# The attention's one-hot from four comparisons with a per-partition scalar instead of one comparison of two tensors

## The chip, the cores and the metric

The kernel runs on one core of one Trainium2 chip. The metric is the device time of one execution in microseconds (us), smaller being better. Engines are named as the profile names them: PE is TensorE (PEld its weight loads), DVE is VectorE, ACT is ScalarE, POOL is GpSimd, SP is SyncE.

## The reference, cut to what matters

Four graph layers run one after the other over 12500 nodes and 200000 edges, each followed by a residual sum and a layer norm. The change lies in the second, which is two graph attentions of four heads:

```python
def gat_layer(x, src, dst, ew, W, att_l, att_r, b):
    n = x.shape[0]
    h = (x @ W).reshape(n, HEADS, HID)
    a_l = jnp.einsum('nhc,hc->nh', h, att_l)
    a_r = jnp.einsum('nhc,hc->nh', h, att_r)
    e = jax.nn.leaky_relu(a_l[src] + a_r[dst], SLOPE) * ew[:, None]
    m = jax.ops.segment_max(e, dst, num_segments=n)
    m = jnp.where(jnp.isfinite(m), m, 0.0)
    ex = jnp.exp(e - m[dst])
    s = jax.ops.segment_sum(ex, dst, num_segments=n)
    alpha = ex / (s[dst] + 1e-16)
    out = jax.ops.segment_sum(h[src] * alpha[:, :, None], dst, num_segments=n)
    return out.reshape(n, HEADS * HID) + b
h = gat_layer(x, src, dst, edge_weight, W1, att_l1, att_r1, b1)
logits = gat_layer(h, src, dst, edge_weight, W2, att_l2, att_r2, b2)
```

## The kernel before

The edges are first sorted by node and padded, so that each chunk of 128 edges belongs to one tile of 128 nodes. There are C = 1664 chunks. Each layer then has an edge stage, which walks over all chunks, and a node stage over the 98 tiles of nodes. The two attentions are two runs of `build_gat`, with buffers named ga and gb. The layers around them are `build_max_edges` (mx), `build_mlp_edges` (ml) and `build_gcn_edges` (gc).

An attention stage works in units of U = 4 chunks, so there are 416 units, and 16 units (GS) make one turn of each engine's loop. Eight units (BU) make a batch, for which the softmax scans are done together. Every engine runs the same loop over units, in the order in which its `unit` function is written, and semaphores tie them together. For unit n:

- POOL (line 976) issues four indirect DMAs that gather the rows of 128 source nodes each into `rows[s]`. It waits for the indices (`idx_ready`) and for the sums of unit n-16, which used the same buffer (`summed`).
- DVE copies the indices eight units ahead (`take_index`, line 1012), and makes the one-hot `hot_b` three units ahead (`make_hot`, line 1019): for each edge, a row of 128 zeros with a one in the place of its destination in the tile. `m_dst[:, chunk, 2]` holds that place for each of the chunk's 128 edges, one per partition, and `iota1_f` holds 1 to 128 in each partition.
- PE transposes the one-hot (line 1227), ACT copies it (line 1179), PE reads with it the destinations' part of the logits (line 1236), and DVE sums and adds it to the part that was gathered (`add_ends`, lines 1026 and 1032). Line 1032 is the place where DVE waits for the gather of unit n to land.
- One and a half batches later (LAG = 12 units) DVE multiplies the gathered rows with the weights of the edges (`weigh`, line 1112), ACT widens the one-hot to float32 (line 1191) and PE sums the edges of each node by a matmul (line 1285). Two units after that DVE adds the four results to `acc` (`add`, line 1133).
- On five units of each batch DVE also takes a step of the softmax chain (`early` and `late`: lines 1053 to 1101), which passes to and fro with PE.

Within a unit DVE's order is: chain step, `add` of unit n-14, chain step, `weigh` of unit n-12, `take_index` on every fourth unit, `make_hot` of unit n+3, `add_ends` of unit n.

The graph convolution (`build_gcn_edges`) makes its one-hot another way, at line 1580: one `tensor_scalar` for each chunk, that compares `iota1_f` with one per-partition scalar and multiplies by another.

Of the kernel before, what the change touches and what calls it, by code (L numbers as in the profile page):

```python
# [15 lines left out]
ALU = mybir.AluOpType  # L16
# [7 lines left out]
P = 128  # L24
# [25 lines left out]
U = 4  # L50
# [6 lines left out]
def wait_again(eng, sem, value):  # L57

    if not (isinstance(value, int) and value <= 0):
        eng.wait_ge(sem, value)  # L60
# [62 lines left out]
def spread(ap, n):  # L123

    return ap.unsqueeze(2).broadcast_to([ap.shape[0], ap.shape[1], n])


def repeat(ap, n):

    return ap.unsqueeze(1).broadcast_to([ap.shape[0], n, ap.shape[1]])  # L130
# [766 lines left out]
def build_gat(nc, T, X, name):  # L897


    with ExitStack() as ctx:  # L900
# [8 lines left out]
        def sb(n, shape, dt=F32):  # L909
            return ctx.enter_context(nc.sbuf_tensor(f"{name}_{n}", shape, dt))  # L910
# [5 lines left out]
        hot_b = [sb(f"hot_b{k}", [P, U, P], BF16) for k in range(GS)]  # L916
# [32 lines left out]
        def chunk(i, s):  # L949
            return i * (GS * U) + s * U  # L950
# [15 lines left out]
        with nc.Block() as block:  # L966
# [37 lines left out]
            def _(dve):  # L1004
# [11 lines left out]

                def make_hot(i, s):
                    wait_again(dve, summed, i * GS + (s + 1 - GS))
                    nc.vector.tensor_tensor(hot_b[s][:, :, :], repeat(T.iota1_f[:, :], U),
                                            spread(T.m_dst[:, bass.ds(chunk(i, s), U), 2], P), ALU.is_equal)\  # L1020
                        .then_inc(hot_ready, 1)

                def add_ends(i, s):

# [91 lines left out]
                def add(i, s):  # L1116
# [4 lines left out]
                    for j in range(U):  # L1121
                        wait_again(dve, added, i * (GS * U) + (U * s + j))
                        acc = T.acc[:, bass.ds(tiles[j] * ROW, ROW)]
                        if j == 0 and s % BU == 0:
# [9 lines left out]
                            .then_inc(added, 1)  # L1134

                make_hot(0, 0)
                make_hot(0, 1)
                make_hot(0, 2)
                link_n = [0]

# [1081 lines left out]
```

## Time and profile before

| what | us |
|---|---|
| median of 3 runs | 17318.75 (17306.3 to 17319.9) |
| the profiled execution | 17317.43 |
| its span (first to last instruction) | 17315.5 |
| attention ga: first to last gather issued | 7437 to 9640 |
| attention gb: first to last gather issued | 9803 to 11993 |
| busy over the span: PE, DVE, POOL | 11704.7, 11631.3, 11635.0 |

The profiled execution lies 1.3 us below the median, so a sum made against it holds for the median as well. The two attention stages take some 4390 us of the time, a quarter. In a row of a group of instructions, the numbers behind the bar are the busy time and the mean duration of one, and then the idle time of the engine just before them with what ended it. "issue" is time in which the engine waited for nothing that the profile shows.

### The profile page before, as it was taken

What the parts mean: (1) busy time and instruction counts of PE and PEld (TensorE: products, weight loads), DVE (VectorE), ACT (ScalarE), POOL (GpSimd) and SP (SyncE); (2) the same over time, 40 slices, a digit from 0 to 9 for tenths busy, and PEclk for the clock granted to TensorE, in tenths of its full rate; (3) what the DMA queues carried; (4) which work ended last, traced back from release to release, by engine and by line L of the source; (5) the groups of instructions that cost most, each with busy time, mean ns of one, the idle gap of its engine ahead of it and who ended that gap; (6) DMA issues with size and microseconds to landing.
All of it is one profiled execution on the core that took longest, in us unless ns stands there. A gap on an engine that the chain in (4) does not pass through costs nothing. (4 is left out here: it accounts for less than half of the span.)

```text
span 17315.5 us, 300248 instructions
## 1 busy us (share of the span) xinstructions
PE 11704.7 (68%) x63207; PEld 9137.0 (53%) x63208; DVE 11631.3 (67%) x33998; ACT 3603.4 (21%) x9389; POOL 11635.0 (67%) x11616
## 2 busy tenths in 40 slices
PE   4777777777756666555555455554599999766665
PEld 2455555555535555444444444444488888533333
DVE  6877787877756666456666466666777777644445
ACT  0011121111111111122222222222344444300000
POOL 0177777777767777367777577775566666577776
PEclk9955555555567777655555555555799999755555
DMA  6033336000063333422222322223333333422223
GB/s 284 29 101 101 101 102 60 2 2 2 2 58 77 77 77 77 71 58 53 54 53 53 47 54 54 54 54 52 83 85 85 85 85 85 83 52 52 52 52 63
DMA packets 1351437, 1155.02 MB, mean 67 GB/s; under 512 B 549127, under 2 KB 1178695, under 8 KB 1337338
## 3 DMA queue, kind: packets, MB, share of 16 engines
q0 software_dynamic: 366272, 661.64, 17.9%
q1 hardware_dynamic: 931005, 483.17, 10.6%
q10 hardware_dynamic: 53792, 6.82, 0.8%
q14 instruction: 322, 2.64, 0.1%
q8 instruction: 46, 0.75, 0.0%
HBM read 871.26 MB, written 285.88 MB: 67 GB/s over the span
## 5 line engine op out<-in xcount | busy, mean ns | idle before, releaser
L512 POOL DMA_INDIRECT s_rec_src<-pls_rec,pls_slot x1563 | 1580.2, 1011 | 1237.1 <-ACT pls_rec L524 761.6
L1353 POOL DMA_INDIRECT ml_rows<-s_h2row,ml_idx x1664 | 1607.6, 966 | 972.0 <-DVE ml_idx L1372 573.9
L976 POOL DMA_INDIRECT ga_rows<-s_hrow,ga_idx x1664 | 1694.8, 1018 | 516.7 <-issue 465.6
L790 POOL DMA_INDIRECT mx_rows<-s_xpad,mx_idx x1664 | 1628.1, 978 | 605.8 <-issue 436.3
L976 POOL DMA_INDIRECT gb_rows<-s_hrow,gb_idx x1664 | 1682.2, 1011 | 515.7 <-issue 441.2
L1549 POOL DMA_INDIRECT gc_rows<-s_h3row,gc_idx x1664 | 1597.2, 960 | 559.4 <-issue 472.6
L512 POOL DMA_INDIRECT s_rec_dst<-pld_rec,pld_slot x1563 | 1571.9, 1006 | 496.3 <-issue 377.5
L1595 PE MATMUL gc_ps<-gc_rows,gc_hot 128*128 128x128 f32 x3328 | 1277.2, 497 | 872.2 <-DMA gc_rows<-s_h3row,gc_idx 469.9
L1595 PEld LDWEIGHTS gc_ps<-gc_rows,gc_hot 128*128 128x128 f32 x3328 | 832.0, 312 | 1317.3 <-DMA gc_rows<-s_h3row,gc_idx 897.7
L622 PE MATMUL pls_ps_at<-pls_table,pls_lo_hot_t 128*128 128x98 f32 x3126 | 1037.7, 448 | 457.6 <-ACT pls_table L530 456.6
L622 PE MATMUL pld_ps_at<-pld_table,pld_lo_hot_t 128*128 128x98 f32 x3126 | 1030.8, 446 | 462.5 <-ACT pld_table L530 461.1
L1285 PE MATMUL gb_ps<-gb_rows,gb_hot 128*128 128x132 f32 x3328 | 831.7, 427 | 486.1 <-DVE gb_rows L1112 302.6
L1285 PE MATMUL ga_ps<-ga_rows,ga_hot 128*128 128x132 f32 x3328 | 828.4, 425 | 481.5 <-DVE ga_rows L1112 300.2
L863 PE MATMUL mx_ps_x<-ident,mx_rows 128*128 128x128 f32 x1664 | 554.4, 382 | 844.4 <-DMA mx_rows<-s_xpad,mx_idx 838.5
L622 PEld LDWEIGHTS pls_ps_at<-pls_table,pls_lo_hot_t 128*128 128x128 f32 x3126 | 794.1, 312 | 543.0 <-ACT pls_table L530 540.3
L622 PEld LDWEIGHTS pld_ps_at<-pld_table,pld_lo_hot_t 128*128 128x128 f32 x3126 | 787.7, 310 | 547.7 <-ACT pld_table L530 544.7
L1285 PEld LDWEIGHTS gb_ps<-gb_rows,gb_hot 128*128 128x128 f32 x3328 | 718.2, 315 | 552.6 <-issue 255.0
L1285 PEld LDWEIGHTS ga_ps<-ga_rows,ga_hot 128*128 128x128 f32 x3328 | 715.0, 313 | 547.5 <-issue 241.2
L863 PEld LDWEIGHTS mx_ps_x<-ident,mx_rows 128*128 128x128 f32 x1664 | 291.7, 179 | 1081.8 <-DMA mx_rows<-s_xpad,mx_idx 1061.8
L1499 PE MATMUL ml_ps_f<-w,ml_hid 128*128 128x128 f32 x6656 | 853.5, 281 | 0.8 <-ACT ml_hid L1454 0.8
L1406 DVE TENSOR_TENSOR acc<-acc,ml_ps_s 128x128 f32 x1664 | 477.6, 287 | 505.2 <-PE ml_ps_s L1507 314.6
L1490 PE MATMUL ml_ps_h<-ml_sin,w 128*128 128x512 f32 x1664 | 805.2, 606 | 0.7 <-ACT ml_sin L1448 0.7
(437 smaller groups left out, 29072.9 us busy)
## 6 DMA issues: line engine op xcount, KB each, us to landing
s_rec_src<-hist_zeros SPq DMA_DIRECT2D x104, 1056.0 KB, 25.1
ml_attr<-s_rec_src SPq DMA_DIRECT2D x416, 256.0 KB
pls_rec<-in_edge_attr_dram SPq DMA_DIRECT2D x390, 256.0 KB
mx_reset<-s_reset_src SPq DMA_DIRECT2D x416, 128.0 KB, 3.0
mx_rows<-s_xpad,mx_idx POOLq DMA_INDIRECT x1664, 2.5
ga_rows<-s_hrow,ga_idx POOLq DMA_INDIRECT x1664, 2.6
gb_rows<-s_hrow,gb_idx POOLq DMA_INDIRECT x1664, 2.6
ml_rows<-s_h2row,ml_idx POOLq DMA_INDIRECT x1664, 2.5
```

Of the source, the lines that this page charges most:

```text
L512: pool.indirect_dma_start(target[:, :], bass.IndirectOffsetOnAxis(ap=slot[g][:, j:j + 1], axis=0), rec[g][:, j, :], None).then_inc(T.moves ...
L622: nc.tensor.matmul(ps_at[k][:, j * NT:(j + 1) * NT], lo_hot_t[k][:, j * P:(j + 1) * P], table[j % 2][:, :], start=True, stop=True).then_in ...
L790: pool.indirect_dma_start(rows[g][:, j, :], None, X.xpad[:, :], bass.IndirectOffsetOnAxis(ap=idx[g][:, j:j + 1], axis=0))\
L863: ins = nc.tensor.transpose(ps_x[g % 2][:, j * P:(j + 1) * P], rows[g][:, j, :], T.ident[:, :])
L976: pool.indirect_dma_start(rows[s][:, j * HEADS:(j + 1) * HEADS, :].rearrange("p h c -> p (h c)"), None, X.hrow[:, :], bass.IndirectOffsetO ...
L1285: ins = nc.tensor.matmul(ps[s % 2][j // 2][:, (j % 2) * ROW:(j % 2 + 1) * ROW], hot[s % 2][:, j, :], rows[s][:, j * HEADS:(j + 1) * HEADS, ...
L1353: pool.indirect_dma_start(rows[g][:, j, :], None, X.h2row[:, :], bass.IndirectOffsetOnAxis(ap=idx[g][:, j:j + 1], axis=0))\
L1406: nc.vector.tensor_tensor(to, to, ps_s[:, j * D:(j + 1) * D], ALU.add).then_inc(added, 1)
L1490: nc.tensor.matmul(ps_h[h][:, :], T.w1[:, h * P:(h + 1) * P], sin[:, :], start=True, stop=True)\
L1499: ins = nc.tensor.matmul(part, hid[h][:, j * P:(j + 1) * P], T.w2[:, h, :], start=(h == 0), stop=(h == 1))
L1549: pool.indirect_dma_start(rows[g][:, j, :], None, X.h3row[:, :], bass.IndirectOffsetOnAxis(ap=idx[g][:, j:j + 1], axis=0))\
L1595: ins = nc.tensor.matmul(ps[g % 2][:, j * D:(j + 1) * D], hot[g % 2][:, j, :], rows[g][:, j, :], start=True, stop=True)
```

## The change

In `make_hot` the single `tensor_tensor`, which compared the row of 1 to 128, repeated four times, with the four chunks' places, each spread over 128 columns, becomes four `tensor_scalar`, each of which compares the row with one value per partition. The result, its type (bf16) and its place stay the same, and the semaphore `hot_ready` is raised by the last of the four. Everything below line 1019 moves down by one line.

```diff
                 def make_hot(i, s):
                     wait_again(dve, summed, i * GS + (s + 1 - GS))
-                    nc.vector.tensor_tensor(hot_b[s][:, :, :], repeat(T.iota1_f[:, :], U),
-                                            spread(T.m_dst[:, bass.ds(chunk(i, s), U), 2], P), ALU.is_equal)\
-                        .then_inc(hot_ready, 1)
+                    for j in range(U):
+                        ins = nc.vector.tensor_scalar(hot_b[s][:, j, :], T.iota1_f[:, :], T.m_dst[:, bass.ds(chunk(i, s) + j, 1), 2],
+                                                      None, ALU.is_equal)
+                    ins.then_inc(hot_ready, 1)
```

On DVE, in the loop of the stage ga, a unit without a chain step behind its `weigh` reads before (ISA and REGISTER_ALU are the sequencer's work on registers, for the places that depend on the loop's counter):

```order
L1112 TENSOR_TENSOR ga_rows<-ga_rows,ga_ex 128x16x32
L60 REGISTER_ALU
L1019 ISA
L1019 TENSOR_TENSOR ga_hot_b<-iota_f,m_dst 128x512
L1025 REGISTER_ALU
L1026 TENSOR_REDUCE ga_dst_end<-ga_ps_a 128x16
L1032 TENSOR_TENSOR ga_z<-ga_rows,ga_dst_end 128x4x4
```

and now:

```order
L1113 TENSOR_TENSOR ga_rows<-ga_rows,ga_ex 128x16x32
L60 REGISTER_ALU
L1020 ISA
L1020 TENSOR_SCALAR ga_hot_b<-iota_f,m_dst 128x128
L1020 ISA
L1020 TENSOR_SCALAR ga_hot_b<-iota_f,m_dst 128x128
L1020 ISA
L1020 TENSOR_SCALAR ga_hot_b<-iota_f,m_dst 128x128
L1020 ISA
L1020 TENSOR_SCALAR ga_hot_b<-iota_f,m_dst 128x128
L1026 REGISTER_ALU
L1027 TENSOR_REDUCE ga_dst_end<-ga_ps_a 128x16
```

One comparison of 512 columns has become four of 128 columns, each with register work of its own; the multiplication before them and the steps behind them keep their order.

Ahead of the loop, where the one-hots of the first three units are made, DVE reads before:

```order
L1012 CAST ga_idx<-m_dst 128x16 x2
L1015 MEMSET acc 128x12936
L1019 TENSOR_TENSOR ga_hot_b<-iota_f,m_dst 128x512 x3
L1146 CAST ga_ar_parts<-ar 128x98x4
L1147 TENSOR_TENSOR ga_ar_left<-ar,ga_ar_parts 128x392
```

and now:

```order
L1012 CAST ga_idx<-m_dst 128x16 x2
L1015 MEMSET acc 128x12936
L1020 TENSOR_SCALAR ga_hot_b<-iota_f,m_dst 128x128 x12
L1147 CAST ga_ar_parts<-ar 128x98x4
L1148 TENSOR_TENSOR ga_ar_left<-ar,ga_ar_parts 128x392
```

Three comparisons have become twelve, in the same place. No instruction of another engine changes or moves.

## Rows read from the trace of the kernel before

**Rows 1.** The page's costliest groups: POOL's gathers in the three stages.

```profile
L976 POOL DMA_INDIRECT ga_rows<-s_hrow,ga_idx x1664 | 1694.8, 1018 | 516.7 <-issue 465.6
L976 POOL DMA_INDIRECT gb_rows<-s_hrow,gb_idx x1664 | 1682.2, 1011 | 515.7 <-issue 441.2
L1549 POOL DMA_INDIRECT gc_rows<-s_h3row,gc_idx x1664 | 1597.2, 960 | 559.4 <-issue 472.6
```

**Rows 2.** Busy time of each engine in stretches of ga and gb.

```profile
8000.00:9000.00 1000.00, 581.66 (x3366) 492.05 (x3367) 650.68 (x2044) 245.34 (x616) 768.35 (x761) 0.55 0.24 53
...
11000.00:11900.00 900.00, 530.05 (x3077) 449.02 (x3077) 591.51 (x1857) 224.55 (x563) 690.53 (x688) 0.55 0.24 54
```

**Rows 3.** Waits, 8000 to 9000 us, gb's from 11000 to 11900: total, times, longest.

```profile
POOL ga_rows L976 <- issue: 214.5, 704, 0.3
...
DVE ga_z L1032 <- DMA ga_rows<-s_hrow,ga_idx: 101.7, 75, 3.6
...
POOL ga_rows L976 <- PE ga_ps L1285: 17.4, 57, 0.3
...
DVE gb_z L1032 <- DMA gb_rows<-s_hrow,gb_idx: 78.3, 52, 2.5
```

**Rows 4.** The line of the gathers: durations in ns, least, median, most.

```profile
L976 POOL DMA_INDIRECT ga_rows<-s_hrow,ga_idx x1664: 951/958/14142, 7436.9 to 9640.0; - x185
L976 POOL DMA_INDIRECT gb_rows<-s_hrow,gb_idx x1664: 951/958/14156, 9803.0 to 11992.5; - x185
```

**Rows 5.** Timeline of ga, POOL, then DVE: start, duration (us), what.

```profile
8643.50 0.96 POOL L976 DMA_INDIRECT ga_rows<-s_hrow,ga_idx  x1 [0.30 <-issue]
8644.76 1.35 POOL L976 DMA_INDIRECT ga_rows<-s_hrow,ga_idx  x1 [0.31 <-issue]
...
8654.40 1.08 POOL L976 DMA_INDIRECT ga_rows<-s_hrow,ga_idx  x1 [0.30 <-issue]
...
8644.60 0.68 DVE L1019 TENSOR_TENSOR ga_hot_b<-iota_f,m_dst 128x512 bf16<-128x512 f32 x1
8645.20 0.20 DVE L1026 TENSOR_REDUCE ga_dst_end<-ga_ps_a 128x16 f32<-128x48 f32 x1
...
8653.96 0.68 DVE L1112 TENSOR_TENSOR ga_rows<-ga_rows,ga_ex 128x512 f32<-128x512 f32 x1
```

**Rows 6.** Timeline, two units in which DVE waits for the gather; POOL, then DVE.

```profile
8628.35 0.95 POOL L976 DMA_INDIRECT ga_rows<-s_hrow,ga_idx  x1 [0.30 <-issue]
...
8626.00 0.19 DVE L1032 TENSOR_TENSOR ga_z<-ga_rows,ga_dst_end 128x16 f32<-128x16 f32 x1 [0.59 <-DMA ga_rows<-s_hrow,ga_idx]
...
8627.74 0.68 DVE L1112 TENSOR_TENSOR ga_rows<-ga_rows,ga_ex 128x512 f32<-128x512 f32 x1
8628.34 0.73 DVE L1019 TENSOR_TENSOR ga_hot_b<-iota_f,m_dst 128x512 bf16<-128x512 f32 x1
...
8630.94 0.19 DVE L1032 TENSOR_TENSOR ga_z<-ga_rows,ga_dst_end 128x16 f32<-128x16 f32 x1 [1.75 <-DMA ga_rows<-s_hrow,ga_idx]
```

**Rows 7.** The convolution: its comparisons' line, its gathers' line, and its timeline.

```profile
L1580 DVE TENSOR_SCALAR gc_hot<-iota_f,m_src x1664: 327/341/585, 15050.5 to 17168.0; 128x128 f32<-128x128 f32 x185
...
L1549 POOL DMA_INDIRECT gc_rows<-s_h3row,gc_idx x1664: 951/957/1032, 15051.2 to 17157.1; - x185
...
15604.45 1.11 DVE L1580 TENSOR_SCALAR gc_hot<-iota_f,m_src 128x128 f32<-128x128 f32 x4
```

**Rows 8.** Timeline of DVE, start of the program: operations without a per-partition scalar.

```profile
4.69 0.22 DVE L164 TENSOR_SCALAR iota_f<-iota_i 128x128 f32<-128x128 int32 x1
4.82 0.15 DVE L165 CAST part_f<-part_i 128x1 f32<-128x1 int32 x1
...
5.02 0.22 DVE L167 TENSOR_SCALAR ident_b<-ident 128x128 bf16<-128x128 f32 x1
```

**Rows 9.** Timeline, seven with two scalars; two scans' lines, without and with a scalar.

```profile
12264.84 1.88 DVE L1883 TENSOR_SCALAR nend_ob<-nodes_b,nend_mean,nend_dev 128x128 f32<-128x128 f32 x7
...
L1061 DVE TENSOR_TENSOR_SCAN ga_fore<-ga_resets,ga_ps_c x52: 411/421/422, 7494.1 to 9665.1; 128x128 f32<-128x128 bf16 x52
...
L1078 DVE TENSOR_TENSOR_SCAN ga_fore<-ga_resets,ga_carry,ga_ps_c x52: 479/480/481, 7500.1 to 9669.2; 128x128 f32<-128x128 bf16 x52
```

## Prediction, made before the changed kernel was run

> **What bounds the kernel now.** Only the two attention stages are touched, so the first question is what sets their pace. Start with the costliest groups of the page [rows 1]. POOL issues 1664 gathers in each attention stage, and in both its busy time and the idle time ahead of it add up to the whole stage: 1694.8 + 516.7 = 2211 us for ga, 1682.2 + 515.7 = 2198 us for gb. The idle part is not waiting. In the waits from 8000 to 9000 us [rows 3] POOL's two rows are 214.5 us in 704 times and 17.4 us in 57 times, both 0.3 us at most and on average: each gather is followed by the same 0.30 us, whatever it is put down to. So POOL never stands still for anybody, and one gather after another sets the pace: 1000 us hold 761 gathers, 1.314 us each or 5.256 us per unit, and in gb 900 us hold 688, 5.233 us per unit [rows 2]. The other engines follow: DVE is busy 650.7 us of 1000 [rows 2], and waits 101.7 us for gathers to land [rows 3].
>
> Then look at how long one gather takes. The median is 958 ns in both attentions [rows 4], but the mean is 1018 and 1011 ns, against 960 ns in the convolution [rows 1], whose median is 957 ns [rows 7]. So in the attentions some gathers are held up. In total this is 1694.8 - 1664 x 0.958 = 101 us in ga and 88 us in gb. One gather of each, of 14.1 us [rows 4], accounts for 13.2 us of it, which leaves 87 and 75 us, **162 us** together. The convolution's is 1597.2 - 1664 x 0.957 = 5 us.
>
> The timeline shows what holds them [rows 5]. The gather that started at 8644.76, 0.16 us after the comparison of line 1019 had begun, took 1.35 us, 0.39 more than the one before it. The one that started at 8654.40, 0.44 us into the multiplication of line 1112, took 0.12 us more. In both the start's distance and the hold add up to 0.55 to 0.56 us: a gather that starts within some 0.56 us of the beginning of such an operation gets on only when that operation is nearly over. Both operations read two large operands from SBUF and last 0.68 us. The convolution's comparisons read one row and per-partition scalars, and there the longest of 1664 gathers took 1032 ns, 75 over the median [rows 7], although those comparisons take four of 1.11 us in all per unit [rows 7].
>
> **What the change removes.** The comparison of two tensors goes, and with it its share of the 162 us. If the two operations met POOL's starts by chance, each would hold it for 0.56 x 0.56 / 2 / 1.314 = 0.119 us per unit, and both together for 0.24 x 832 = 198 us in the two stages. The measured 162 is 0.82 of that, so chance is a fair picture, and the comparison's share is about half, **81 us**. It may be more. In the units in which DVE waits for the landing, the order in time repeats: the addend is made at 8626.00, the multiplication begins 1.74 us later and the comparison 2.34 us later, while a gather starts at 8628.35, that is 2.35 later [rows 6]. That is 0.61 us after the multiplication's beginning, just beyond its reach, and right on the comparison's. (That very gather, level with the beginning, slipped through in 0.95 us and the comparison took 0.73.) So all 162 us are the upper bound of what can be won.
>
> **What it adds on POOL.** The new comparisons are nearest to those of line 1580: 128 columns, one tensor and per-partition scalars. Those cost POOL 5 us in a stage with 1.11 us of them per unit; 0.87 us of them (below) would cost 4 us, **8 us** in both stages. Also, DVE will now wait for the landing in fewer units, because POOL is quicker and DVE has more to do. Where it doesn't wait, the multiplication of line 1112 meets POOL by chance again. DVE waits in 75 of 190 units of ga and in 52 of 172 of gb [rows 2, 3]; with a third of the waiting time left (below) I take a seventh of the units. Then the multiplication holds POOL for 0.119 x 0.82 x 6/7 = 0.084 us per unit, 70 us in all, where half of the 162, 81 us, is what it is charged with now. I don't book these 11 us as a gain of their own but as the error of the split.
>
> **What it adds on DVE.** Before, the comparison costs DVE 0.60 us, from its start at 8644.60 to the next operation's at 8645.20 [rows 5]. What a comparison of 128 columns with one per-partition scalar costs, no row shows, but two neighbours do. Without a scalar operand per partition, float32 in and bf16 out, it lasts 0.22 us, and the next operation starts 0.13 us after one [rows 8]. With two such scalars it lasts 0.34 us, and seven of them in 1.88 us start (1.88 - 0.34) / 6 = 0.257 us apart [rows 9]; the convolution's, with register work between them as here, are no further apart: (1.11 - 0.34) / 3 = 0.257 [rows 7]. A scan becomes 59 ns longer by one such scalar [rows 9], half of the 120 ns between 0.22 and 0.34. So I take the middle: 0.28 us long, 0.196 us apart, four in 0.87 us from first start to last end and 0.78 us to the next operation's start. That is **0.18 us more per unit** than now, with 0.13 x 4 = 0.52 (0.08 less) and 0.257 x 4 = 1.03 (0.43 more) as the bounds of the overlapped case.
>
> What hides this: DVE's waits for landings, 101.7 us in 190 units or 0.535 us each, and 78.3 us in 172 units or 0.455 us each [rows 2, 3]. If POOL gains 85 us in 832 units (0.10 us each) and DVE gives 0.18, some 0.2 us per unit are left, and POOL still sets the pace. DVE may also fall behind for a few units: its buffers are 16 deep, and POOL never waits for the sums today [rows 3]. Nothing else is behind `make_hot` on DVE but `add_ends` of the same unit; PE transposes the one-hot a unit or more later.
>
> The Trainium skill's page "VectorE: DVE Perf Modes" speaks against the change in its section on the TRN2 errata: each operation pays a fixed latency, so many small tiles pay it many times, and one should use 512 elements or more. Here that is so, 0.78 against 0.60 us by the rows above, but it falls on the engine that waits.
>
> **The sum.** The time removed is 81 us, plus the 11 us that I left open, less 8 us for the new comparisons: between 73 and 84. Taking the repeated order of [rows 6] as a reason for the upper end, I book 82 us. From the profiled 17317.4 us that gives 17235 us, and as the median lies 1.3 us above, **17236 us**, 0.48% faster. A measurement of this kernel can tell about 0.2% (35 us) from no change.
>
> **The rivals.** First, *the hold moves to the multiplication*. Its meetings with POOL are not chance but a pattern that repeats with the loop, and may settle where it is met more often. If every unit's multiplication met one gather with the mean hold of 0.28 us, that were 233 us, more than now. For a result within 35 us of now, it would have to come from 81 to about 130 us. For it: with fewer waits the phase isn't held where it spares the multiplication. Against it: a hold also pushes the next gather away. It would give 17285 to 17330 us; chance 0.15.
>
> Second, *DVE becomes the bound* and the kernel slower. DVE has 0.535 and 0.455 us to give per unit. If the four comparisons ran one column per cycle or one by one without overlap, 0.28 + 0.035 = 0.31 us apart, they would take 1.25 us, 0.65 more than now. The stages would then be 0.115 and 0.195 us per unit longer, 0.155 x 832 = 129 us: 17447 us. It decides from 0.50 us more, 0.275 us per comparison. For it: even with two scalars they are 0.257 apart, near that point, and there DVE and POOL would be level, at 17265 us or so. Against it: one scalar must be cheaper than two, and line 167 shows the bf16 output at full speed. Chance 0.08.
>
> Third, *the comparisons hold POOL too*. If a row of four that touch held a gather till its end like one operation of 0.87 us, the reach would be 0.75 us, the hold 0.75 x 0.75 / 2 / 1.314 = 0.21 us per unit against 0.12, and the stages would be 0.09 x 0.82 x 832 = 64 us longer: 17383 us. Against it stand the 75 ns at most in the convolution [rows 7]. Chance 0.05. The Trainium skill's "GPSIMD Engine Reference", section 1 (Specifications), says that GpSimd shares its SBUF interfaces with VectorE, and that it meets DVE operations with two SBUF inputs or in a mode that uses both ports. The first half agrees with the 0.39 us of [rows 5]; the second would put the new comparisons under suspicion as well, and is this rival.
>
> Fourth, *more is won*: the multiplication too is spared, as DVE's order in time stays as in [rows 6], and 110 to 150 us go: 17170 to 17208 us. Chance 0.12.
>
> **How the numbers follow.** My forecast's own band, 17205 to 17280, has 0.60. With the fourth case and those below 17283, faster has 0.72. Same, the first rival, has 0.15, and slower, with the second and third, 0.13. The range reaches from 17170, nearly all holds gone, to 17330, the end of the first rival; the slower cases above it, 0.13, and a little below are left out.
>
> **What would show it.** In the profile of the changed kernel: the gathers' median stays at 958 ns while their mean falls from 1018 and 1011 to about 985; no gather that starts within a comparison takes more than some 75 ns longer, while some in the multiplication still take up to 0.4 us more; the comparisons last 0.28 us and are 0.2 us apart; DVE's waits for landings shrink from 101.7 us in 1000 to 30 to 50 but don't vanish; POOL's idle time stays at 0.30 us per gather. The prediction is wrong if POOL waits for `summed`, if the comparisons are more than 0.275 us apart, or if the multiplication's holds grow by more than the comparison's were.

## The result, and the profile after

The changed kernel takes 17212.06 us (median of 4 runs, 17206.87 to 17215.21) where the kernel before takes 17314.88 us in the same comparison: a ratio of 0.9941, 95% interval 0.9924 to 0.9958. The prediction was 17236 us, 24 us above. The profiled execution took 17215.21 us, with a span of 17213.3 us against 17315.5 before, 102 us less.

The lines of POOL's gathers in the costliest groups of the page answer to [rows 1]:

```profile
L976 POOL DMA_INDIRECT gb_rows<-s_hrow,gb_idx x1664 | 1644.2, 988 | 516.4 <-issue 432.6
L976 POOL DMA_INDIRECT ga_rows<-s_hrow,ga_idx x1664 | 1638.1, 984 | 515.9 <-issue 447.4
L1550 POOL DMA_INDIRECT gc_rows<-s_h3row,gc_idx x1664 | 1592.9, 957 | 560.5 <-issue 495.7
```

The idle time behind the bar is what it was, 516 us; the busy time fell by 56.7 and 38.0 us. POOL still never waits, and its gathers became shorter in the mean. The line's own rows answer to [rows 4], with the comparisons' line below (least, median and most in ns, then first and last start):

```profile
L976 POOL DMA_INDIRECT ga_rows<-s_hrow,ga_idx x1664: 951/955/13673, 7433.3 to 9579.2; - x185
L976 POOL DMA_INDIRECT gb_rows<-s_hrow,gb_idx x1664: 949/955/13683, 9740.4 to 11892.6; - x185
...
L1020 DVE TENSOR_SCALAR ga_hot_b<-iota_f,m_dst x1664: 165/279/484, 7445.9 to 9578.5; 128x128 bf16<-128x128 f32 x185
```

From first to last gather ga takes 2145.8 us in place of 2203.1, and gb 2152.2 in place of 2189.5, together 94.5 of the 102 us. The busy times and waits from 8000 to 9000 us (the columns of [rows 2, 3]) show DVE closer behind:

```profile
8000.00:9000.00 1000.00, 608.80 (x3478) 518.81 (x3478) 707.47 (x2686) 253.80 (x637) 762.03 (x781) 0.55 0.22 55
```

```profile
POOL ga_rows L976 <- issue: 208.5, 684, 0.3
...
POOL ga_rows L976 <- PE ga_ps L1286: 29.6, 97, 0.3
DVE ga_z L1033 <- DMA ga_rows<-s_hrow,ga_idx: 22.4, 12, 3.1
```

There are 781 gathers in 1000 us, 1.280 us each, where there were 761. DVE's busy time per unit is 707.47 / 195.25 = 3.62 us against 3.42 before, and its waits for landings fell from 101.7 to 22.4 us. The timeline, POOL and then DVE, shows a gather inside each of the two operations:

```profile
8542.20 1.41 POOL L976 DMA_INDIRECT ga_rows<-s_hrow,ga_idx  x1 [0.30 <-issue]
...
8888.59 1.03 POOL L976 DMA_INDIRECT ga_rows<-s_hrow,ga_idx  x1 [0.30 <-issue]
...
8542.10 0.68 DVE L1113 TENSOR_TENSOR ga_rows<-ga_rows,ga_ex 128x512 f32<-128x512 f32 x1
...
8888.51 0.87 DVE L1020 TENSOR_SCALAR ga_hot_b<-iota_f,m_dst 128x128 bf16<-128x128 f32 x4
8889.29 0.20 DVE L1027 TENSOR_REDUCE ga_dst_end<-ga_ps_a 128x16 f32<-128x48 f32 x1
```

The multiplication still holds a gather by 0.46 us. The comparisons hold theirs by 0.08 us, although it starts 0.08 us into a row of four. The four last 0.87 us and cost DVE 0.78 us to the next start, to the hundredth the values that the prediction had taken from the middle between its two neighbours.

The following table is for every kernel of this document. Each gather of the two stages but the first of each is taken, the median of its stage is subtracted from its duration, and the rest is booked on the DVE operation that ran at its start. "Idle" is POOL's idle time beyond 0.305 us per gather. All is in us, ga and gb together, from the profiled executions. These lie up to 27 us from the medians of their kernels (after_again: 17228.56 against 17255.09), so the table tells where time goes, and the medians tell how much:

| kernel | comparison | multiplication | all holds | idle | first to last gather |
|---|---|---|---|---|---|
| before | 118.7 | 40.8 | 162.4 | 3.1 | 4392.6 |
| after | 9.9 | 63.5 | 78.6 | 3.3 | 4298.1 |
| after, again (after_again) | 10.2 | 63.1 | 80.1 | 8.6 | 4304.8 |
| four_tt | 29.4 | 63.1 | 100.9 | 2.6 | 4319.8 |
| one_ts | 25.7 | 74.5 | 107.7 | 4.0 | 4328.5 |
| more_ts1 | 6.8 | 115.8 | 136.3 | 26.2 | 4388.8 |
| more_ts2 | 12.1 | 46.4 | 60.1 | 159.0 | 4445.4 |
| weigh2 | 6.7 | 54.2 | 69.5 | 4.1 | 4289.8 |
| weigh4 | 9.2 | 18.6 | 33.3 | 50.0 | 4299.5 |
| swapped | 8.5 | 118.9 | 129.0 | 102.2 | 4447.4 |
| mx_too | 13.1 | 91.5 | 108.5 | 3.5 | 4328.2 |
| mx_weigh2 | 6.1 | 54.3 | 68.2 | 8.5 | 4292.8 |
| mx_only | 93.9 | 52.7 | 151.6 | 6.0 | 4384.5 |

So the change took away 83.8 us of holds. Nearly all of the rest of the stages' 94.5 us is the median gather, 955 ns in place of 958, times 3328: 10 us.

One relation holds for the held gathers of these traces. In the kernel before, 407 of the 443 gathers that started within a comparison were held by more than 0.02 us. Whether they started 0.05 or 0.5 us into it, they got on some 0.13 us before the comparison ended, and so did those held in the multiplication. A gather that started later than that wasn't held.

### The profile page after: what moved, and what is told of

The parts are those of the page before. It is cut to its first block and busy times, and to the rows that moved or that the text cites. A ratio compares the mean times of both kernels' runs of the same rounds, so it can differ in the third digit from the quotient of the medians.

```text
span 17213.3 us, 305048 instructions
## 1 busy us (share of the span) xinstructions
PE 11739.7 (68%) x63207; PEld 9183.3 (53%) x63208; DVE 11799.7 (69%) x36494; ACT 3598.7 (21%) x9389; POOL 11525.2 (67%) x11616
## 5 line engine op out<-in xcount | busy, mean ns | idle before, releaser
L976 POOL DMA_INDIRECT gb_rows<-s_hrow,gb_idx x1664 | 1644.2, 988 | 516.4 <-issue 432.6
L976 POOL DMA_INDIRECT ga_rows<-s_hrow,ga_idx x1664 | 1638.1, 984 | 515.9 <-issue 447.4
```

The costliest lines, as they stand in the source:

```text
L976: pool.indirect_dma_start(rows[s][:, j * HEADS:(j + 1) * HEADS, :].rearrange("p h c -> p (h c)"), None, X.hrow[:, :], bass.IndirectOffsetO ...
```

## The experiments

The theory: POOL sets the pace of both stages, and the time goes with how long DVE's operations keep its gathers from getting on. The first four ask what it is in an operation that holds a gather, and when DVE becomes the bound. They ran beside a kernel before of 17325.4 us, 10.5 us above that of the result, and the expected times are counted from the changed kernel's 17212 us there; where two times are from different chips, their ratios are the better guide.

**four_tt**: two tensors again, but four short comparisons.

```diff
                     for j in range(U):
-                        ins = nc.vector.tensor_scalar(hot_b[s][:, j, :], T.iota1_f[:, :], T.m_dst[:, bass.ds(chunk(i, s) + j, 1), 2],
-                                                      None, ALU.is_equal)
+                        ins = nc.vector.tensor_tensor(hot_b[s][:, j, :], T.iota1_f[:, :],
+                                                      T.m_dst[:, bass.ds(chunk(i, s) + j, 1), 2].broadcast_to([P, P]), ALU.is_equal)
```

> The one-hot is again made by comparisons of two tensors in SBUF, but by four of 128 columns instead of one of 512. Theory (an operation with two operands from SBUF holds a gather that starts in its first part, until it is nearly over): each lasts some 0.285 us, so its reach is 0.56 - (0.68 - 0.285) = 0.16 us, and the four hold POOL for 4 x 0.16 x 0.16 / 2 / 1.29 = 0.04 us per unit, 33 us in both stages where the comparisons with a scalar cost 8: some 17237 us, with gathers in these comparisons up to 0.16 us longer. Rival 1 (only the length of one operation matters, the form of its operands doesn't): the time of the changed kernel, 17212 us, and holds as there. Rival 2 (operations with two operands that follow each other hold a gather through all of them): 0.2 us more per unit, about 17350 us. DVE's cost per unit is the same within 0.1 us in all of them.

It took 17254.54 us, 0.9958 of the kernel before (0.9942 to 0.9975), some 7 us over the expected 17237 if the chip's 10.5 us are taken off. The comparisons' holds are 29.4 us where 33 were expected. Cutting the comparison in four, with its form kept, thus takes 89 of the 109 us that it lost in the changed kernel, and the form 19 more. The other way round the shares are others, as the next run shows. The timeline has the hold, 0.14 us for a gather that starts with the third of four (they start 0.20 us apart, so that the third began at 8627.41):

```profile
8627.42 1.09 POOL L976 DMA_INDIRECT ga_rows<-s_hrow,ga_idx  x1 [0.30 <-issue]
...
8627.00 0.89 DVE L1020 TENSOR_TENSOR ga_hot_b<-iota_f,m_dst 128x128 bf16<-128x128 f32 x4
```

**one_ts**: one long comparison with a scalar.

```diff
-                    for j in range(U):
-                        ins = nc.vector.tensor_scalar(hot_b[s][:, j, :], T.iota1_f[:, :], T.m_dst[:, bass.ds(chunk(i, s) + j, 1), 2],
-                                                      None, ALU.is_equal)
-                    ins.then_inc(hot_ready, 1)
+                    nc.vector.tensor_scalar(hot_b[s][:, :, :], repeat(T.iota1_f[:, :], U), T.m_dst[:, bass.ds(chunk(i, s), 1), 2],
+                                            None, ALU.is_equal).then_inc(hot_ready, 1)
```

> One comparison with a per-partition scalar over all 512 columns; it takes the first chunk's places for all four chunks, so that the one-hots of three chunks in four are wrong and the work is otherwise the same. Theory (the form decides, not the length): no gather that starts in it is held by more than some 0.08 us, although it lasts 0.48 us; DVE gets 0.38 us back per unit, which changes little as POOL sets the pace: 17195 to 17215 us. Rival (the length decides): a reach of 0.36 us and 0.05 us of hold per unit, about 17245 us, with gathers up to 0.36 us longer.

It took 17264.43 us, 0.9966 (0.9953 to 0.9978), above both expectations; its interval overlaps that of the changed kernel (0.9924 to 0.9958), so that it is the slower one is seen in the holds, 107.7 us against 78.6, although DVE does less. Of these 29 us the comparison has 16 and the multiplication 11. The theory that the form alone decides falls, as the comparison with a scalar holds a gather too, once it is long. But its rival falls short as well: with 512 columns in one piece, the form alone took the comparison's holds from 118.7 to 25.7 us. Either half of the change, the cut or the form, would have brought most of what both brought. Timeline, POOL and then DVE:

```profile
8013.34 0.95 POOL L976 DMA_INDIRECT ga_rows<-s_hrow,ga_idx  x1 [0.30 <-issue]
...
8333.59 1.19 POOL L976 DMA_INDIRECT ga_rows<-s_hrow,ga_idx  x1 [0.30 <-issue]
...
8013.27 0.53 DVE L1019 TENSOR_SCALAR ga_hot_b<-iota_f,m_dst 128x512 bf16<-128x512 f32 x1
...
8333.48 0.48 DVE L1019 TENSOR_SCALAR ga_hot_b<-iota_f,m_dst 128x512 bf16<-128x512 f32 x1
```

The gather that starts 0.11 us in is held 0.24 us. Distance and hold make 0.35 us, the operation's 0.48 less 0.13. The same difference stands in the other kernels: 0.68 less 0.56 in the multiplication above, 0.28 less 0.16 in four_tt. So in either form a gather gets on some 0.13 us before the operation's end. The form shows in the length, 0.48 in place of 0.68 us, and in who yields at the beginning: the gather that starts 0.07 us in isn't held, and the comparison takes 0.53 us in place of 0.48. In the trace of one_ts 108 gathers within the comparison's first 0.08 us got through so. Between two tensors that was seen only within 0.04 us of the start, as in [rows 6]. For an operation of 0.28 us that leaves a stretch of some 0.08 us in which it can hold at all, and this fits four short ones with a scalar being nearly free for POOL. The Trainium skill's "GPSIMD Engine Reference", section 1 (Specifications), names two SBUF inputs and the two-port mode as the cases that meet on the shared interfaces; the 0.46 us of the multiplication agrees with it. The 0.24 us of the comparison with a scalar would be its second case; no run here shows in which mode that comparison ran.

**more_ts1** and **more_ts2**: one or two comparisons more per unit, to load DVE.

```diff
                     if then := close(i, s, 3):
                         make_hot(*then)
+                        for j in range(1):
+                            nc.vector.tensor_scalar(spare[:, j, :], T.iota1_f[:, :], T.m_dst[:, bass.ds(chunk(*then) + j, 1), 2],
+                                                    None, ALU.is_equal)
```

> The changed kernel with one more comparison per unit, whose result nobody reads: 0.196 us more on DVE. In the changed kernel DVE still waits 0.13 us (ga) and 0.16 us (gb) per unit for landings. Theory (POOL sets the pace and DVE is just behind it): DVE becomes the bound by 0.03 to 0.07 us per unit, so 17212 + 20 to 60 us, and its waits for landings all but vanish. Rival (DVE is still far from the bound, as its waits on PE shrink when it is late): 17212 us within 10. Rival (DVE is the bound already): 0.196 x 832 = 163 us more, 17375 us.

> Two more comparisons per unit, 0.39 us more on DVE, the results unread. Theory: DVE is the bound, 0.23 to 0.26 us per unit over POOL's pace of now: 17212 + 190 to 220 us = 17400 to 17430 us, slower than the kernel before. Rival (DVE far from the bound): under 17260 us.

They took 17322.35 us, 0.9998 (0.9988 to 1.0008), and 17376.27 us, 1.0026 (1.0016 to 1.0035). The first is outside all three expectations, even with the chip's 10.5 us taken off, but not because DVE was the bound: POOL's idle time rose by 23 us only, while the multiplication's holds rose from 63.5 to 115.8 us. Only with two more does DVE's pace show, as 159 us of idle time on POOL. The rows of more_ts2's gathers:

```profile
L977 POOL DMA_INDIRECT gb_rows<-s_hrow,gb_idx x1664 | 1638.0, 984 | 574.0 <-issue 431.1 <-PE gb_ps L1290 130.5 <-DVE gb_idx L1013 12.4
L977 POOL DMA_INDIRECT ga_rows<-s_hrow,ga_idx x1664 | 1635.8, 983 | 613.9 <-issue 442.8 <-PE ga_ps L1290 160.5 <-DVE ga_idx L1013 10.6
```

POOL now waits for the sums on PE (160.5 and 130.5 us; that includes gathers with the usual 0.30 us), and these wait mostly for DVE's multiplication (110.5 us from 8000 to 9000 us). The time is nevertheless at least 24 us under the 17400 to 17430 us that were expected. Of that, 18.5 us are holds, 60.1 us in all where the changed kernel has 78.6.

The next four ask whether the multiplication's holds are a pattern, and what takes them away.

**weigh2** and **weigh4**: the multiplication in halves, and in quarters (a step of 1 in place of 2).

```diff
-                    r = rows[s][:, :, 0:HID]
-                    nc.vector.tensor_tensor(r, r, spread(ex[k][:, c:c + U, :].rearrange("p u h -> p (u h)"), HID), ALU.mult)\
-                        .then_inc(hx_ready, 1)
+                    for a in range(0, U, 2):
+                        b = a + 2
+                        r = rows[s][:, a * HEADS:b * HEADS, 0:HID]
+                        ins = nc.vector.tensor_tensor(r, r, spread(ex[k][:, c + a:c + b, :].rearrange("p u h -> p (u h)"), HID),
+                                                      ALU.mult)
+                    ins.then_inc(hx_ready, 1)
```

> The changed kernel with the multiplication of line 1113 in two halves of 256 columns. In the changed kernel's profile the multiplications hold POOL for 29.5 us (ga) and 34.0 us (gb) of the holds' 36 and 42. Theory (a hold lasts until the operation that runs is nearly over, so it goes with the square of its length): each half lasts 0.42 us and reaches 0.25 us, so the two hold half of what the one held, 32 us less; DVE pays 0.07 us per unit, less than the 0.13 and 0.16 it waits for landings: about 17180 us, or 0.992 of the kernel before. Rival (two operands hold POOL through both halves): no change, 17212 us.

> The multiplication in four quarters of 128 columns. DVE pays 0.2 us per unit, as much as in the kernel with one more comparison, which took 100 us more than the changed kernel. This tells apart why that one was slow. Theory (its multiplications met POOL's starts more often and held them for 116 us in place of 64, and DVE itself was the bound for some 25 us only): quarters hold for no more than 15 us in all, 50 us less than the changed kernel, and DVE's bound gives 25 us back: 17180 to 17200 us. Rival (DVE's work was the bound there): 17300 us or more here as well.

They took 17210.06 us, 0.9941 (0.9924 to 0.9957), and 17228.66 us, 0.9955 (0.9938 to 0.9972), beside a kernel before of 17311.47 us. Both missed their expected times, 17180 and 17180 to 17200 us. The time of weigh2 is the one that its rival gave, but not by the rival's reason: no hold is longer than 0.25 us, so that a gather gets on behind the first half. The halves are met more often, though, by 466 gathers in place of 326, and the multiplication's sum fell by 9 us and not by 32. With quarters it fell to 18.6 us, where at most 15 were expected, and 47 us came back as POOL's idle time, where 25 were expected. The load on DVE is that of more_ts1 (the four take 0.81 us to the next operation's start, 0.21 more than the one did), and the two stages take 89 us less: in more_ts1 it was the holds and not DVE's pace that cost the most.

**swapped**: the multiplication behind the comparisons.

```diff
-                    if past := close(i, s, -LAG):
-                        weigh(*past)
                     if s % 4 == 0:
                         if then := close(i, s, 8):
                             take_index(*then)
                     if then := close(i, s, 3):
                         make_hot(*then)
+                    if past := close(i, s, -LAG):
+                        weigh(*past)
```

> The changed kernel with the multiplication behind the comparisons in DVE's order instead of ahead of them; no operation is added or removed. Theory (where the multiplication falls between POOL's starts is a pattern of DVE's order in time): its holds change by more than 15 us in at least one stage and the time with them, with nothing else changed, in a direction that I can't tell: 17170 to 17260 us. Rival (it meets POOL's starts by chance, whatever the order): holds of 30 to 40 us per stage as in the changed kernel and 17212 us within 10.

It took 17367.17 us, 1.0035 (1.0021 to 1.0049), slower than the kernel before and outside the range. Without one operation more, the multiplication's holds went from 63.5 to 118.9 us and POOL's idle time from 3 to 102 us. The starts lie more often on its first part: 111 of the 355 gathers that start within it do so in its first 0.08 us, against 50 of 326 in the changed kernel. One of them starts 0.02 us behind its beginning, with 0.53 us of hold:

```profile
8583.20 1.49 POOL L976 DMA_INDIRECT ga_rows<-s_hrow,ga_idx  x1 [0.30 <-issue]
...
8583.18 0.69 DVE L1113 TENSOR_TENSOR ga_rows<-ga_rows,ga_ex 128x512 f32<-128x512 f32 x1
```

POOL's idle time lies before gathers that the sums on PE released:

```profile
L976 POOL DMA_INDIRECT ga_rows<-s_hrow,ga_idx x1664 | 1668.5, 1003 | 565.2 <-issue 428.7 <-PE ga_ps L1286 121.4 <-DVE ga_idx L1012 15.1
```

In the changed kernel 61.3 us stand in that place. That the sums are late because the multiplication has moved back within the unit is argued, not shown.

**mx_too**: the same replacement in the first layer's edge stage, on top of the changed kernel.

```diff
-                    nc.vector.tensor_tensor(hot[g % 2][:, :, :], repeat(T.iota1_f[:, :], U),
-                                            spread(T.last_src[:, bass.ds(i * 4 * U + g * U, U)], P),
-                                            ALU.is_equal).then_inc(hot_ready, 1)
+                    for j in range(U):
+                        ins = nc.vector.tensor_scalar(hot[g % 2][:, j, :], T.iota1_f[:, :],
+                                                      T.last_src[:, bass.ds(i * 4 * U + g * U + j, 1)], None, ALU.is_equal)
+                    ins.then_inc(hot_ready, 1)
```

> The changed kernel with the same replacement in the first layer's edge stage, where line 835 compares two tensors over 512 columns and POOL's gathers (line 790) last 978 ns in the mean and 947 in the median, 52 us over the median in all. DVE waits there 0.7 us per unit for PE just ahead of line 835, so its 0.18 us more should be hidden. Theory: the holds of that stage fall from 52 to about 8 us, and the time by about 40 us, to 17170 us. Rival (the scan of line 832 and the chain through PE set the pace in that stage): the holds go and the time stays within 10 us of 17212.

It took 17203.64 us, 0.9936 (0.9919 to 0.9952). The stage did what was expected, from 2155.4 to 2112.9 us between first and last gather. Its gathers before and in this kernel:

```profile
L790 POOL DMA_INDIRECT mx_rows<-s_xpad,mx_idx x1664 | 1628.1, 978 | 605.8 <-issue 436.3 <-DVE mx_idx L809 152.2 <-PE mx_ps_x L863 17.3
```

```profile
L790 POOL DMA_INDIRECT mx_rows<-s_xpad,mx_idx x1664 | 1576.3, 947 | 613.6 <-issue 439.4 <-DVE mx_idx L809 164.4 <-PE mx_ps_x L864 9.7
```

But the attentions, with not an instruction of theirs changed, took 30 us more, all of it in holds: 108.5 us where the changed kernel has 78.6. The time, 8 us under the changed kernel's, is within the rival's 10 us, but the rival had the first layer's stage not getting shorter, and it did. Neither of the two theories had the attentions' loss.

**mx_weigh2** (mx_too and weigh2 together), **after_again** and **mx_only** (the edit of mx_too in the kernel before) ran together.

> The changed kernel with both further edits: the four comparisons in the first layer's edge stage, and the multiplication of the attentions in two halves. With the first alone that stage took 43 us less, but the attentions' holds, with not one instruction changed there, rose from 36 and 42 to 51 and 58 us; with the second alone they were 33 and 37 us. Theory (halves not only hold less, they also leave less to the pattern): first layer's stage 2113 us, attention stages 2140 to 2155 us each, total 17160 to 17180 us, 0.991 to 0.992 of the kernel before. Rival (the attentions take back whatever another stage gains): 17205 us, 0.9937 as with the first alone.

> The changed kernel itself once more, beside the others on one chip. Theory: 0.994 of the kernel before, and in the profile holds of 36 and 42 us in the attention stages if the pattern belongs to the program, or up to 51 and 58 us if it depends on the execution.

> The kernel before with the four comparisons in the first layer's edge stage alone; the attentions are those of the kernel before. Theory: that stage falls from 2156 to 2113 us; the attentions' holds stay large, 87 and 75 us give or take 15 each, as each unit has two operations of 0.68 us there, the comparison more than half of it: 17255 to 17300 us. Rival (the comparison's share of 119 in 162 us was this execution's luck): the shares of the two operations are about even here.

On that chip the kernel before took 17354.43 us. mx_weigh2 took 17198.41 us, **0.9912** (0.9897 to 0.9927), the best of all; the changed kernel 17255.09 us, 0.9946 (0.9933 to 0.996); mx_only 17293.45 us, 0.9967 (0.9955 to 0.9979). The attentions of mx_weigh2 kept the small holds of weigh2, 68.2 us. The stages of mx_weigh2 and its ratio came out as expected; its time in us did not, on a chip with a slower kernel before. The changed kernel on another chip has the same holds as at first within 2 us, and gather by gather too: of the 529 that were held by more than 0.02 us at first, 452 were again. Between the changed kernel and mx_too, with the same instructions in the attentions, it is 177 of 529. So the pattern belongs to the program and not to the execution, as far as two executions tell. In mx_only the comparison holds 93.9 us and the multiplication 52.7, so that the comparison has more than half, as the theory had it. The kernel before, with the same two stages, has 118.7 and 40.8.

## Why the prediction was right, and where not

*What bounds the kernel* held. POOL's idle time per gather is the same before and after, and 83.8 of the 102 us are holds that are gone.

*What the change removes* is the step that was off. It put 81 us on the comparison, by chance meetings with a glance at the repeated order. The comparison's share was 119 us, and 109 of them went. The step that failed is the inference that chance was a fair picture because 162 us is 0.82 of 198. By that formula each operation would hold 99 us; the comparison held 119 and the multiplication 41, and only their sum looked like chance. The reason is the one given beside the number and not weighed enough: gathers fell on the comparison's first part by the pattern. In its trace 229 of 443 started in the comparison's first 0.2 us, and 34 of 323 in the multiplication's. But part of that share is this program's own, as mx_only shows with 94 us.

*What it adds on POOL*: 8 us for the new comparisons, 9.9 measured. The multiplication, which was to hold 70 us, holds 63.5; but it had held 41 and not 81, so that it took back 23 us, where the prediction had 11 us of gain. The first rival was at work, at a fifth of the gain. The two errors have opposite signs, and the sum, 82 us, lies beside the 83.8 us by that: it is luck, and not a split that was right.

*What it adds on DVE*: 0.28 us each, 0.87 us in all and 0.78 to the next start were forecast and measured. Busy time per unit grew by 0.20 us. The waits for landings fell further than the 30 to 50 us in 1000, to 22.4.

*The remaining 18 us* of the 102 were in no term: 10 us from the median gather of the attentions, about 4 us in the convolution, whose median gather is 955 ns in place of 957, and the last few us spread over the rest. The prediction had named an unchanged median of 958 ns as a sign, and that sign missed. Its sign for the comparisons, at most some 75 ns of hold, held in 486 of 491 gathers, and the longest hold there was 88 ns.

*The rivals*: more_ts1, swapped and mx_too are the first rival made real, by 28 to 55 us more of the multiplication's holds than in the changed kernel. The second starts to act at one more comparison (26 us of idle time), and decides at two, 0.39 us more, where the prediction had the point at 0.32 us beyond the new cost. Of the third, the comparisons' own hold, one_ts shows that it exists, with 25.7 us at 512 columns; at 128 columns it is small by the length. The fourth, that the multiplication is spared too, didn't come: its holds grew from 41 to 63.5 us. That the time came within 4 us of that rival's range is due to the 18 us that no term had.

## What to carry to other kernels

Where a queue of gathers on POOL sets the pace, compare the mean with the median of its gathers: the difference times their number is what held gathers cost it, here nearly all of it on two operations of DVE. Only gathers that start more than 0.13 us before the end of such an operation are held, and they until then, so that by chance meetings a long operation costs more than the short ones that it is cut into, and cutting can pay although DVE works more for it. How much is no law: in four, the comparison lost 89 of 119 us, in halves the multiplication 9 of 64, since the meetings aren't by chance. One operation of 0.68 us, the multiplication, held POOL for 41 to 119 us in these kernels. Replace or cut as long as DVE waits for somebody; look again at POOL's idle time when it doesn't. And count on a share of such a gain to come or go by where the remaining long operations fall in time: here 30 us moved between two programs with the same instructions in those stages.

## What the runs showed of the hardware that was not expected

- A long comparison with a per-partition scalar holds a gather as well: 0.24 us at 512 columns. In both forms, and at 128, 256 and 512 columns, the gather gets on some 0.13 us before the operation's end.
- With a scalar, the operation yields to a gather that starts in its first 0.08 us or so (0.53 us in place of 0.48), and the gather takes 0.95 us. With two tensors this was seen for starts in the first 0.04 us alone (0.73 us in place of 0.68), and not for all of them: in swapped such gathers were held for 0.51 us and more.
- The median gather differs by program: it is 955 ns in the attentions of eight kernels, in both profiles of the changed one, and 958 ns in the kernel before, mx_only, more_ts1 and more_ts2. What sets these 3 ns isn't known; no run was made for it.
